# First part of a two-part transformer kernel: a share of lambda's renewal on GpSimd, high halves on ScalarE, new orders of work

## What was changed

The seven operations of an item's renewal are parted in two: the first four (`sums`) may run on GpSimd, into buffers of its own in SBUF, and do so for items 0, 1, 2, 3, 5, 6, 7, 8, 9 and 13; the other three stay on VectorE. On GpSimd the fourth is an addition of two strided halves instead of a reduction. The high halves of q and k run on ScalarE for five of the eight (quads 0, 2 and 3). The identity's load has its own semaphore, so that the transposes of h don't wait for the other five loads. Scores and loads are issued by halves, and the orders of all four engines are new. With them ScalarE's squares of W go from 16 to 12 and its `wf` from 8 to 2, VectorE's `wf` from 2 to 3, and GpSimd's squares from 47 to 51 and its `wf` from 2 to 7.

```diff
--- before.py
+++ after.py
@@ -48,44 +48,49 @@
 SRING, WRING = 3, 2
 
 PE_STEPS = """
-    queries.0 keys.0 score.0.0 values.0 score.0.1 keys.1 score.0.2 queries.1 values.1 score.1.0 keys.2 score.1.1
-    score.1.2 queries.2 score.2.0 score.2.1 values.2 queries.3 score.2.2 keys.3 values.3 score.3.0 score.3.1
-    score.3.2 lam.0 final.0.0 final.0.1 weigh.0.0 final.0.2 lam.1 final.1.0 weigh.0.1 weigh.0.2 turn.0 final.1.1
-    lam.2 final.1.2 weigh.1.0 final.2.0 weigh.1.1 weigh.1.2 final.2.1 turn.1 weigh.2.0 final.2.2 weigh.2.1 lam.3
-    weigh.2.2 final.3.0 turn.2 final.3.1 final.3.2 weigh.3.0 weigh.3.1 weigh.3.2 turn.3
+    keys.0 queries.0 keys.1 score.0.0.0 values.0 score.0.0.1 score.0.1.0 queries.1 score.0.1.1 score.0.2.0
+    score.0.2.1 keys.2 score.1.0.0 score.1.0.1 score.1.1.0 score.1.1.1 score.1.2.0 score.1.2.1 values.1 keys.3
+    queries.2 score.2.0.0 score.2.0.1 values.2 score.2.1.0 score.2.1.1 score.2.2.0 score.2.2.1 queries.3 score.3.0.0
+    score.3.0.1 score.3.1.0 score.3.1.1 values.3 score.3.2.0 score.3.2.1 lam.0 final.0.0 final.0.1 lam.1 final.0.2
+    weigh.0.0 weigh.0.1 final.1.0 final.1.1 weigh.0.2 final.1.2 turn.0 lam.2 weigh.1.0 final.2.0 weigh.1.1 weigh.1.2
+    final.2.1 turn.1 final.2.2 lam.3 weigh.2.0 final.3.0 weigh.2.1 weigh.2.2 final.3.1 turn.2 final.3.2 weigh.3.0
+    weigh.3.1 weigh.3.2 turn.3
...
-    values.0 root.0.0 root.0.1 values.1 square.0.1 root.0.2 root.0.3 square.0.3 root.1.0 square.1.0 root.1.1
-    root.1.2 square.1.2 root.1.3 root.2.0 root.2.1 square.2.0 root.2.2 root.2.3 values.2 square.2.3 root.3.0
-    root.3.1 root.3.2 root.3.3 root.4.0 root.4.1 root.4.2 root.4.3 root.5.0 root.5.1 square.4.3 square.5.0 root.5.2
-    root.5.3 square.5.2 root.6.0 root.6.1 root.6.2 root.6.3 root.7.0 root.7.1 square.7.0 root.7.2 root.7.3
-    square.7.2 root.8.0 root.8.1 root.8.2 root.8.3 square.8.3 root.9.0 root.9.1 root.9.2 root.9.3 square.9.2
-    root.10.0 values.3 root.10.1 root.10.2 root.10.3 rf.0.0 wf.0.0 root.11.0 root.11.1 rf.0.1 root.11.2 root.11.3
-    rf.0.2 wf.0.1 root.12.0 root.12.1 root.12.2 wf.0.2 root.12.3 rf.1.0 root.13.0 root.13.1 root.13.2 root.13.3
-    copy.0 root.14.0 square.13.2 root.14.1 root.14.2 rf.1.1 wf.1.0 root.14.3 rf.1.2 square.14.3 rf.2.0 root.15.0
-    root.15.1 copy.1 root.15.2 root.15.3 rf.2.1 square.15.3 wf.2.1 rf.2.2 wf.2.2 copy.2 rf.3.0 rf.3.1 wf.3.1 rf.3.2
-    wf.3.2 copy.3
+    high.0.1 high.0.0 values.0 root.0.0 root.0.1 root.0.2 root.0.3 square.0.3 values.1 root.1.0 root.1.1 root.1.2
+    root.1.3 square.1.2 root.2.0 root.2.1 high.2.0 high.3.1 root.2.2 root.2.3 root.3.0 root.3.1 square.3.0 root.3.2
+    root.3.3 root.4.0 root.4.1 values.2 root.4.2 square.4.2 root.4.3 root.5.0 root.5.1 root.5.2 root.5.3 high.3.0
+    root.6.0 root.6.1 root.6.2 root.6.3 square.6.2 square.6.1 root.7.0 root.7.1 root.7.2 root.7.3 root.8.0 root.8.1
+    root.8.2 root.8.3 square.8.2 root.9.0 root.9.1 square.9.1 root.9.2 values.3 root.9.3 root.10.0 root.10.1
+    root.10.2 root.10.3 root.11.0 root.11.1 root.11.2 root.11.3 square.11.2 rf.0.0 square.11.1 root.12.0 root.12.1
+    root.12.2 rf.0.1 root.12.3 root.13.0 rf.0.2 root.13.1 root.13.2 root.13.3 root.14.0 root.14.1 root.14.2
+    square.14.0 rf.1.0 root.14.3 square.14.3 rf.1.1 copy.0 rf.1.2 root.15.0 root.15.1 root.15.2 root.15.3 rf.2.0
+    copy.1 rf.2.1 rf.2.2 wf.2.1 rf.3.0 wf.3.0 copy.2 rf.3.1 rf.3.2 copy.3
...
-    square.0.0 square.0.2 square.1.1 square.1.3 square.2.1 square.2.2 square.3.0 square.3.1 square.3.2 square.3.3
-    square.4.0 square.4.1 square.4.2 square.5.1 square.5.3 square.6.0 square.6.1 square.6.2 square.6.3 square.7.1
-    square.7.3 square.8.0 square.8.1 square.8.2 square.9.0 square.9.1 square.9.3 square.10.0 square.10.1 square.10.2
-    square.10.3 square.11.0 square.11.1 square.11.2 square.11.3 square.12.0 square.12.1 square.12.2 square.12.3
-    square.13.0 square.13.1 square.13.3 square.14.0 square.14.1 square.14.2 wf.1.1 wf.1.2 square.15.0 square.15.2
+    square.0.0 square.0.1 square.0.2 square.1.0 square.1.1 sums.0 square.1.3 square.2.0 square.2.1 sums.1 square.2.2
+    square.2.3 square.3.1 sums.2 square.3.2 square.3.3 square.4.0 square.4.1 square.4.3 sums.3 square.5.0 square.5.1
+    square.5.3 square.5.2 square.6.0 square.6.3 sums.5 square.7.0 square.7.1 square.7.2 square.7.3 sums.6 square.8.1
+    square.8.0 sums.7 square.8.3 square.9.0 square.9.2 square.9.3 sums.8 square.10.1 square.10.0 square.10.3
+    square.10.2 sums.9 square.11.0 square.11.3 wf.0.0 square.12.0 square.12.1 square.12.2 square.12.3 square.13.0
+    square.13.1 square.13.2 square.13.3 wf.0.2 square.14.1 square.14.2 sums.13 wf.1.0 wf.1.1 square.15.0 square.15.2
+    square.15.3 wf.2.0 wf.2.2 wf.3.2
...
-    split.0 load.0.0 load.0.1 load.0.2 split.1 load.1.0 moments.0.0 moments.0.1 load.1.1 moments.0.2 moments.0.3
-    load.1.2 split.2 update.0 moments.1.0 load.2.0 moments.1.1 moments.1.2 load.2.1 moments.1.3 moments.2.0 update.1
-    moments.2.1 moments.2.2 moments.2.3 load.2.2 update.2 moments.3.0 moments.3.1 moments.3.2 split.3 moments.3.3
-    moments.4.0 update.3 moments.4.1 moments.4.2 moments.4.3 moments.5.0 moments.5.1 moments.5.2 update.4
-    moments.5.3 moments.6.0 moments.6.1 moments.6.2 update.5 moments.6.3 moments.7.0 load.3.0 moments.7.1 update.6
-    moments.7.2 load.3.1 moments.7.3 moments.8.0 load.3.2 update.7 moments.8.1 split_lam.0 moments.8.2 add.0
-    moments.8.3 moments.9.0 moments.9.1 update.8 moments.9.2 moments.9.3 moments.10.0 moments.10.1 moments.10.2
-    moments.10.3 update.9 update.10 moments.11.0 split_lam.1 moments.11.1 moments.11.2 add.1 moments.11.3 update.11
-    moments.12.0 moments.12.1 moments.12.2 moments.12.3 update.12 moments.13.0 moments.13.1 out.0 moments.13.2
-    moments.13.3 update.13 split_lam.2 moments.14.0 add.2 moments.14.1 moments.14.2 moments.14.3 update.14 wf.2.0
-    square.15.1 moments.15.0 out.1 moments.15.1 moments.15.2 moments.15.3 update.15 split_lam.3 add.3 out.2 wf.3.0
-    out.3
+    low.0.1 low.0.0 high.1.1 load.0.0.0 load.0.0.1 load.0.1.0 low.1.1 high.1.0 low.1.0 load.0.1.1 load.0.2.0
+    load.0.2.1 lam0.0 high.2.1 load.1.0.0 load.1.0.1 load.1.1.0 load.1.1.1 low.2.1 load.1.2.0 load.1.2.1 lam0.1
+    moments.0.0 moments.0.1 moments.0.2 moments.0.3 moments.1.0 update.0 moments.1.1 moments.1.2 moments.1.3 low.2.0
+    moments.2.0 load.2.0.0 update.1 moments.2.1 moments.2.2 load.2.0.1 moments.2.3 moments.3.0 update.2 load.2.1.0
+    load.2.1.1 moments.3.1 load.2.2.0 load.2.2.1 lam0.2 moments.3.2 moments.3.3 moments.4.0 moments.4.1 moments.4.2
+    update.3 moments.4.3 moments.5.0 moments.5.1 sums.4 low.3.1 update.4 low.3.0 moments.5.2 moments.5.3 moments.6.0
+    moments.6.1 moments.6.2 update.5 moments.6.3 moments.7.0 moments.7.1 load.3.0.0 moments.7.2 load.3.0.1
+    moments.7.3 update.6 load.3.1.0 load.3.1.1 moments.8.0 load.3.2.0 update.7 moments.8.1 load.3.2.1 lam0.3
+    split_lam.0 moments.8.2 moments.8.3 moments.9.0 update.8 moments.9.1 moments.9.2 add.0 moments.9.3 moments.10.0
+    moments.10.1 moments.10.2 update.9 moments.10.3 sums.10 update.10 split_lam.1 moments.11.0 moments.11.1
+    moments.11.2 moments.11.3 sums.11 moments.12.0 update.11 moments.12.1 moments.12.2 moments.12.3 wf.0.1 sums.12
+    update.12 moments.13.0 moments.13.1 add.1 moments.13.2 moments.13.3 moments.14.0 moments.14.1 moments.14.2
+    update.13 moments.14.3 sums.14 update.14 split_lam.2 out.0 wf.1.2 add.2 square.15.1 moments.15.0 moments.15.1
+    moments.15.2 moments.15.3 sums.15 update.15 split_lam.3 out.1 add.3 out.2 wf.3.1 out.3
...
+        def high_ready(unit, q, which):
+
+            if which == 0:
+                unit.wait_ge(s_m, M[f"q{q}"] + 1)
+                due(unit, s_mout, M[f"q{q - 1}"] + 1 if q else 0)
+            else:
+                unit.wait_ge(s_k, q + 1)
+                due(unit, s_kout, q)
+
         def square(engine, unit, i, h):
             unit.wait_ge(s_root, i * QUAD + h + 1)
             w = W[:, i % WRING, h, :]
             engine.tensor_tensor(w, w, w, ALU.mult).then_inc(square_due(i, h)[0], 1)
 
+        def pool_sums(i):
+            return f"sums.{i}" in POOL_STEPS.split()
+
...
-            sp.dma_start(ident[:, :], t["consts"][:, C_ID:C_ID + P]).then_inc(const_in, 16)
+            sp.dma_start(ident[:, :], t["consts"][:, C_ID:C_ID + P]).then_inc(ident_in, 16)
...
-            pe.wait_ge(const_in, 96)
+            pe.wait_ge(ident_in, 16)
+            turn_h()
+            pe.wait_ge(const_in, 80)
             pe.wait_ge(masks, 2)
             pe.wait_ge(cleared, 1)
-            turn_h()
...
+            def high_act(q, which):
+                high_ready(act, q, which)
+                nc.scalar.activation(high[:, which, :], (psM, psO)[which][:, :], ACT.Identity,
+                                     bias=ones_row if which else zero[:, 0:1]).then_inc(s_high[which], 1)
...
+            def sums_up(i):
+
+                before = 7 * i
+                hcounts = fixed[:, 1:1 + 2 * NU].rearrange("p (c t) -> p c t", t=2)
```

(103 more changed lines are left out.)

## What the kernel has to compute

```python
s = jnp.einsum('bhnd,bhmd->bhnm', Q, K) * scale
s_masked = jnp.where(mask, s, -1e+30)          # causal
lam = s_masked.max(-1) + 1.0
for _ in range(4):
    d = jnp.maximum(lam[..., None] - s, EPS)
    w = jnp.where(mask, d ** (-1.0), 0.0)
    f = w.sum(-1) - 1.0
    fp = -1.0 * jnp.where(mask, d ** (-2.0), 0.0).sum(-1)
    lam = lam - f / fp
d = jnp.maximum(lam[..., None] - s, EPS)
p = jnp.where(mask, d ** (-1.0), 0.0)
p = p / p.sum(-1, keepdims=True)
out = jnp.einsum('bhnm,bhmd->bhnd', p, V)
```

## The kernel as it stood

| | |
|---|---|
| time, median of 3 (lowest to highest) | 679.77 us (679.12 to 680.22) |
| the profiled execution's own time | 683.29 us |
| its span on the slowest core (core 1); all cores | 681.3 us; 670.5 to 681.3 us |
| busy over the whole span: TensorE, VectorE, ScalarE, GpSimd | 520.7, 511.0, 474.3, 339.5 us |
| first roots of the first item start | 29.76 us |
| GpSimd's idle time before squares of W, the longest of it (before the first square) | 77.3 us, 28.2 us |
| last renewal of lambda ends | 204.8 us |
| the second part's first matmul | 231.56 us |

### One profiled run, no edit

The page is one execution under the profiler, slowest core; times in us unless marked ns, Lnnn a source line. Parts: engine busy times, 40 slices in busy tenths (PEclk is TensorE's granted clock), DMA queues, the critical chain, the costliest instruction groups (busy, mean ns, idle before and its releaser), DMA issues.

```text
span 681.3 us, 19378 instructions; the slowest of 8 cores (670.5 to 681.3 us)
## 1 busy us (share of the span) xinstructions
PE 520.7 (76%) x7888; PEld 359.6 (53%) x7888; DVE 511.0 (75%) x1042; ACT 474.3 (70%) x768; POOL 339.5 (50%) x212
## 2 busy tenths in 40 slices
PE   2854401233357688999999999999999999999985
PEld 1422200111123446777777767686867676867663
DVE  3699999999982575778687777777786768776842
ACT  2259999999795354585868676867677676858552
POOL 1115968878720173727282827373636454545420
PEclk9999999975576587999999999999999999999996
DMA  8000000000000355443835293518361738072610
GB/s 225 33 1 1 0 0 1 0 0 1 0 1 0 78 123 146 96 118 99 216 87 127 61 243 95 130 33 222 113 159 32 179 111 193 18 172 70 146 44 15
DMA packets 37750, 57.71 MB, mean 85 GB/s; under 512 B 3808, under 2 KB 30944, under 8 KB 36384
## 3 DMA queue, kind: packets, MB, share of 16 engines
q1 hardware_dynamic: 37664, 56.49, 32.9%
HBM read 19.26 MB, written 0.26 MB: 29 GB/s over the span
## 4 chain that ended last, share of the span: by engine, by line
PE 49%; DMA 5%; DVE 3%; issue 3%; ACT 3%; SPq 2%; POOL 1%; POOLq 0%; DVEq 0%; ACTq 0%
PE pb L947 12%; PE pb L1010 7%; PE pb L963 6%; PE pb L1022 5%; PE pb L982 4%; DMA vr<-v 4%; PE pb L1044 3%; PE pb L956 3%; PE pb L992 2%; PE pb L1027 2%; PE pb L1062 1%; SPq L878 1%; PE pb L1035 1%; PE pb L973 1%; DMA qkn<-nf 1%
## 5 line engine op out<-in xcount | busy, mean ns | idle before, releaser
L286 POOL TENSOR_TENSOR W<-W 128x1280 f32<-128x1280 f32 x47 | 108.0, 2319 | 77.3 <-ACT W L497 77.3
L1285 DVE TENSOR_TENSOR m<-pb,tab 128x1024 f32<-128x1024 f32 x96 | 111.9, 1217 | 25.0 <-ACT sq L1118 24.3
L497 ACT ACTIVATE W<-S,lam 128x512 f32<-128x512 f32 (+3 forms) x256 | 118.5, 549 | 17.0 <-DVE lam L612 16.0
L1252 POOL TENSOR_TENSOR pr<-pr,rsum 128x512 f32<-128x512 f32 x48 | 49.5, 1042 | 160.0 <-DVE rsum L1332 160.0
L1246 POOL TENSOR_TENSOR m<-m 128x1024 f32<-128x1024 f32 x48 | 112.2, 2357 | 0.0
L617 DVE BATCH_NORM_STATS2 stats<-W 128x6 f32<-128x512 f32 (+3 forms) x256 | 103.4, 477 | 1.0 <-ACT W L503 0.7
L1304 DVE SCALAR_TENSOR_TENSOR nf<-pb,m 128x1024 f32<-128x1024 f32 x48 | 58.7, 1222 | 42.0 <-POOL m L1246 16.4
L1240 POOL TENSOR_TENSOR sqs<-sq 128x512 f32<-128x512 f32 x48 | 61.1, 1274 | 41.5 <-ACT sq L1118 41.4
L1118 ACT ACTIVATE sq<-pb 128x1024 f32<-128x1024 f32 x48 | 49.3, 1027 | 31.0 <-PE pb L947 31.0
L1123 ACT ACTIVATE pb<-pb,cst 128x512 f32<-128x512 f32 x48 | 31.7, 661 | 39.7 <-PE pb L963 39.7
L982 PEld LDWEIGHTS pb<-qkn 64*32 64x32 f32 x3072 | 45.1, 107 | 25.0 <-issue 25.0
(11 more groups left out here) (143 smaller groups left out, 1059.8 us busy)
## 6 DMA issues: line engine op xcount, KB each, us to landing
qkn<-nf SPq DMA_DIRECT2D x96, 256.0 KB, 4.1
vr<-v SPq DMA_DIRECT2D x12, 768.0 KB, 6.2
wqkv_sb<-wqkv SPq DMA_DIRECT2D x12, 384.0 KB, 6.5
wqkv_odd<-wqkv SPq DMA_DIRECT2D x12, 384.0 KB, 6.1
wo_sb<-wod SPq DMA_DIRECT2D x6, 512.0 KB, 4.8
vr<-v SPq DMA_DIRECT2D x18, 128.0 KB, 6.3
w_sb<-w1d SPq DMA_DIRECT2D x6, 341.0 KB, 6.6
rope<-consts SPq DMA_DIRECT2D x1, 1536.0 KB, 12.6
```

The lines of the kernel that those rows point to most:

```text
L286: engine.tensor_tensor(w, w, w, ALU.mult).then_inc(square_due(i, h)[0], 1)
L497: ins = nc.scalar.activation(W[:, i % WRING, h, c], S[:, q % SRING, h, c], ACT.Abs_reciprocal_sqrt, bias=lam[:, q, m:m + 1])
L1252: nc.gpsimd.tensor_tensor(x, x, rsum[:, g % 2, :].unsqueeze(2).broadcast_to([P, 8, 2 * WIN]), ALU.mult)\
L1285: nc.vector.tensor_tensor(out[:, g % 2, :, :].rearrange("p b n -> p (b n)"), bank(f"qk{g}"), tab[:, n % 2, kind, :, :, :].rearrange("p b a ...
```

## Expected

ScalarE and VectorE together bound the first part; net reliefs of about 10.5 and 11 us, not all to be had, start the second part 8 to 9 us sooner, its length unchanged: 671.2 us, range 664.5 to 679.

## Timing with the edit

The edit saved 0.55% of the run time.

| | before | changed |
|---|---|---|
| time, median of 6 runs each (lowest to highest) | 680.09 us (679.12 to 682.17) | 676.36 us (674.53 to 696.09) |
| ratio, with its 95% interval | | 0.9945 (0.9925 to 0.9966) |
| span of the profiled execution, slowest core | 681.3 us | 673.9 us |
| first roots start | 29.76 us | 25.80 us |
| last renewal of lambda ends | 204.8 us | 196.35 us |

The kernel is faster by 0.55% (0.34 to 0.75%), some 3.7 us. The highest of the changed kernel's times is of a run with one die disturbed, which the ratio leaves out. The traces show where the time came from: the second part starts 5.7 us sooner in the median of the cores and is as long as before, within its spread over the cores (441 to 450 us in both).

A forecast was written before the change was run, and what follows sets the result against it.

The forecast's parts named there:

- net about 11 us: VectorE, first part: loses small operations (8.3 us) and five high halves (3.7 us), gains about 1.2 us of final squares.
- Some goes to waits of VectorE on GpSimd's slower squares and sums.: First part: part of the relief of about 11 us is lost to these waits; no separate size given.
- All three engines end up nearly full.: First part: GpSimd takes about 38 us more, ScalarE and VectorE stay nearly full, so not all relief is had.
- ScalarE's relief: First part: ScalarE loses squares and final squares, some 5 + 9 us, gains five high halves; net about 10.5 us.
- the 14 that I had estimated: GpSimd, first part: 40 small operations taken over, an estimated 14 us with their hand-offs.
- The head, "1 to 3 us": Start of the kernel: the earlier transposes and the shared split give 1 to 3 us.
- The tail: After the last renewal, a chain through all engines: it gets slower final squares; no size given.
- The rival that I named: First part: sums queue behind GpSimd squares, ScalarE waits about 1.5 us for lambda ten times; 684 us; slower 0.12.

## Afterwards

### Why the prediction was wrong

I forecast 671.2 us, 8.6 us below the 679.77 of before that I had, with chances of 0.82 for faster. The kernel is faster, and at 676.36 us within the range of 664.5 to 679, but only by 3.7 us.

**The main cause.** The change puts the sums of ten items into SBUF, where the other operand of lambda's correction (`inv`) lies already, and here a VectorE instruction with two SBUF operands waited for the GpSimd instruction that ran. The ten corrections took 1598 ns in the mean in place of 182, 14.2 us more in all, on the engine that is full in the stretch (58.9 of 60 us). With the ten reciprocals in PSUM, and nothing else changed, they took 179 ns, and the kernel 673.65 us (ratio to the kernel before 0.9875, where the changed kernel has 0.9945); casts and copies of lambda, which go from SBUF to SBUF, then waited in their place. With lambda's high half in PSUM as well, the kernel took 662.34 us (0.976), and the second part started at 210.85 us, against 225.1 in the changed kernel. With the ten sums put back on VectorE and the rest of the change kept, it took 672.01 us (0.9859).

The Trainium skill (SBUF — State Buffer, section "Who interferes with whom") says that a DVE (VectorE) instruction with two SBUF inputs contends with a GpSimd instruction that reads SBUF, that the contention is an exclusive lock, and that the order of issue decides who is blocked. The traces agree: 1598 ns in the mean of the ten with two SBUF operands, nine of them beside a busy GpSimd and the tenth, which found it idle, at 184 ns; and 179 to 182 ns with one of the two operands in PSUM. The same section names `copy` and `cast` among the instructions that can contend when their operands meet the conditions of a two-port mode. The traces agree here too: with the reciprocals in PSUM a copy of 16 elements from SBUF to SBUF took 2055 ns in the mean, and 186 ns once its source was in PSUM.

**The step that failed: "net about 11 us" for VectorE.** I priced what VectorE lost at old durations (ten times four operations of about 0.2 us, five high halves of q and k, less one final square) and took it, without a reason, that the three operations of each renewal that stay with it keep theirs. The first half held: 8.3 + 3.5 - 1.2 = 10.6 us by the traces of the two kernels. The second didn't: the corrections grew by 14.2 us, while lambda's casts and copies, which waited in the same way before, fell from 6.6 to 3.8. The sum is +0.8 us, where I had -11, and VectorE's busy time over the whole span went from 511.0 to 511.4 us. The diff showed where the operands lie: `total` is `sums_pool` in SBUF, and `inv` is in SBUF. And the trace of the kernel before had a sign of the wait: its copies of 16 elements from SBUF to SBUF took 1020 ns in the mean and its casts 632, where its corrections of the same size took 182.

**"Some goes to waits of VectorE on GpSimd's slower squares and sums."** That was the right pair of engines and the wrong kind of wait. VectorE's idle time before its statistics is 1.5 us after and 1.0 before. What it lost does not stand in the idle column but inside a busy instruction.

**"All three engines end up nearly full."** Between 110 and 170 us VectorE had 58.9 of 60 us, but ScalarE 52.5 and GpSimd 51.9. ScalarE's relief came as counted (squares 20.1 to 15.1 us, final squares 12.7 to 3.8, high halves 3.4 more: 10.5 us), but it turned into waits for a renewed lambda, 18.3 us in 8 waits against 1.1 us before. With both small tiles in PSUM they are 3.9 us. With the sums back on VectorE they are still 13.2 us, so they tell of VectorE's load as a whole and not of the long corrections alone. GpSimd's sums cost 10.5 us of busy time and some 2.4 us between them, near the 14 that I had estimated.

**The head, "1 to 3 us".** The first roots start 4.0 us sooner (29.76 to 25.80 us), so this was mis-sized to the low side.

**The tail.** From the last renewal to the second part it takes 28.5 us in place of 26.6. I had named slower final squares there, and GpSimd's narrow one does take 2.2 us where ScalarE's took 1.05; that they are the cause was not tested.

**The balance.** On the profiled cores: 4.0 us from the head, 4.5 us from the stretch of the Newton steps (175.0 to 170.55 us), less 1.9 us in the tail, makes 6.6 us. The median of the cores gives 5.7 us, and the measured times 3.7 us with 2.3 to 5.1 by the interval. The profiled execution of the kernel before took 683.29 us, more than any of its six measured times, so the two profiled executions lie 7.3 us apart where the medians lie 3.7; what makes the difference between the traces and the medians is not shown. The rival that I named, a kernel of 684 us because lambda comes late from GpSimd's queue, didn't come about. Half of its mechanism did, as ScalarE's waits show: lambda came late, but from VectorE, which was full and, in the corrections, held by GpSimd's squares.

### What to carry to other kernels

When a tile moves from PSUM to SBUF so that GpSimd can write it, price anew the VectorE instructions that read it: count each one's operands in SBUF, and take two of them, or a copy or cast from SBUF to SBUF, as a wait of up to one GpSimd instruction (here up to 3.5 us, beside a final square of 3.6). Such a wait stands under busy time; look for small instructions whose mean is far above that of their neighbours of the same size, and see whether their ends fall together with those of GpSimd's. One operand in PSUM took it away here (1598 to 179 ns). All such instructions have to be dealt with, as a wait freed in one place can turn up at the next.

### What the runs showed that I had not expected

- Freeing ten corrections (14.2 us) made eight other instructions of 16 elements slower by 9.0 us in all, and freeing those too let the second part start 9.95 us sooner.
- Two SBUF operands cost unlike amounts by how the two engines meet: 0.42 us for each correction when VectorE writes the sums itself, and 1.42 us when GpSimd hands them over and then starts its next square.
- With the reciprocals and lambda's high half in PSUM, VectorE's narrow final square, both operands in SBUF, took 3104 ns, where it took 1212 in the changed kernel.
- The wait goes the other way too. In the changed kernel VectorE began a final square with both operands in SBUF at 158.93 us and ended it at 161.20; the square that GpSimd began at 159.12, 0.2 us later, took 4.26 us, where GpSimd's squares otherwise take 2.32.

```profile
158.93 2.27 DVE L312 TENSOR_TENSOR WF<-WF 128x2048 f32<-128x2048 f32 x1
...
159.12 4.26 POOL L303 TENSOR_TENSOR W<-W 128x1280 f32<-128x1280 f32 x1 [0.49 <-ACT W L525]
```
